# Doubling products in 64x64 tiles with rotated columns, and one projection for mix, decay and beta

**Profile.** One profiled execution on the slowest core, in us unless ns is written; L12 is line 12 of the kernel. 1 busy time (PEld: TensorE's weight loads), 2 busy tenths in 40 slices (PEclk: granted clock), 3 DMA queues, 4 the chain that ended last, 5 costly groups with the idle time before them and its releaser, 6 DMA issues.

```text
span 535.2 us, 14989 instructions; the slowest of 8 cores (527.9 to 535.2 us)
## 1 busy us (share of the span) xinstructions
PE 474.4 (89%) x5611; PEld 351.4 (66%) x5611; DVE 370.3 (69%) x1037; ACT 312.0 (58%) x810; POOL 245.4 (46%) x337
## 2 busy tenths in 40 slices
PE   7898999989988867888888898999999999999964
PEld 6776676766766655654565576776777766867853
DVE  2758668796897689655678657777678687594532
ACT  1776877869896394534553356656556555655401
POOL 1227444464553346657659342463455353454121
PEclk9889999999998599999999899999999999999888
DMA  7773000000000002100000800000000000000000
GB/s 154 165 191 114 29 2 2 2 2 2 2 3 1 4 1 67 41 9 2 2 2 1 322 2 1 2 1 1 3 2 0 4 1 2 1 10 4 11 10 10
DMA packets 18266, 15.87 MB, mean 30 GB/s; under 512 B 9150, under 2 KB 17044, under 8 KB 18196
## 3 DMA queue, kind: packets, MB, share of 16 engines
q1 hardware_dynamic: 17108, 14.65, 9.8%
q10 hardware_dynamic: 1088, 0.27, 0.3%
HBM read 14.40 MB, written 0.52 MB: 28 GB/s over the span
## 4 chain that ended last, share of the span: by engine, by line
PE 33%; issue 12%; POOL 8%; DVE 5%; ACT 2%; POOLq 0%; DVEq 0%; ACTq 0%
PE a_projected L1530 8%; PE a_Q L1654 4%; PE a_Q L1666 4%; PE a_Z L1654 3%; POOL f_rc L2029 2%; PE a_turned L1564 2%; PE a_Q L1618 2%; PE a_turned L1576 2%; PE a_Q L1591 2%; POOL f_qk L2035 1%; PE a_Q L1603 1%; PE a_projected L1541 1%; PE a_Z L1657 1%; POOL a_rn L1131 1%; POOL a_ro L1166 1%
## 5 line engine op out<-in xcount | busy, mean ns | idle before, releaser
L1940 ACT ACTIVATE f_E<-f_masked,f_nmax 128x192 f32<-128x192 f32 (+1 forms) x88 | 38.9, 444 | 15.8 <-DVE f_nmax L1751 15.6
L479 PE MATMUL a_projected<-a_xT,a_wA 128*128 128x256 f32 x160 | 44.4, 419 | 2.3 <-DMA a_wA<-in_Wk_dram 2.2
L1530 PE MATMUL a_projected<-r_wqkv,f_xT 128*128 128x512 f32 x80 | 40.4, 632 | 2.5 <-ACT f_xT L1896 2.5
L2024 POOL TENSOR_TENSOR f_rn<-f_rf,r_nhalf 128x8 f32<-128x8 f32 x24 | 40.2, 1673 | 2.0
L2029 POOL TENSOR_TENSOR f_rc<-f_rc,f_rs 128x512 f32<-128x512 f32 x24 | 30.4, 1268 | 14.2 <-DVE f_rs L1737 13.9
L479 PEld LDWEIGHTS a_projected<-a_xT,a_wA 128*128 128x128 f32 x160 | 30.9, 206 | 8.2 <-DMA a_xT<-in_xT_dram 2.4
L1751 DVE CUSTOM_DVE_ANT_0 f_masked<-r_mask,a_turned 128x192 f32<-128x192 f32 (+1 forms) x88 | 27.1, 349 | 13.0 <-PE a_turned L1564 12.8
L1045 ACT ACTIVATE a_TG<-a_Q 128x512 f32<-128x512 f32 x40 | 24.0, 600 | 18.0 <-PE a_Q L585 17.4
L1904 ACT ACTIVATE f_sq<-a_projected 128x512 f32<-128x512 f32 (+1 forms) x24 | 14.3, 597 | 32.8 <-PE a_projected L1530 27.0
L1530 PE MATMUL a_projected<-f_wqkv,f_xT 128*128 128x512 f32 (+1 forms) x68 | 32.3, 597 | 0.1
L593 PE MATMUL a_Q<-a_TG 128*64 128x128 f32 x160 | 26.7, 292 | 6.2 <-ACT a_G L1047 5.5
(11 more groups left out here) (230 smaller groups left out, 1426.0 us busy)
## 6 DMA issues: line engine op xcount, KB each, us to landing
a_xT<-in_xT_dram SPq DMA_DIRECT2D x8, 256.0 KB, 9.0
r_wqkv<-in_wqkv_dram SPq DMA_DIRECT2D x1, 1536.0 KB, 9.7
f_wqkv<-in_wqkv_dram SPq DMA_DIRECT2D x1, 1536.0 KB
r_w<-in_w_dram SPq DMA_DIRECT2D x1, 1364.0 KB
f_w<-in_w_dram SPq DMA_DIRECT2D x1, 1364.0 KB
r_X<-in_x_dram SPq DMA_DIRECT2D x1, 896.0 KB, 9.4
r_rope<-in_rope_dram SPq DMA_DIRECT2D x1, 896.0 KB, 11.7
r_w<-in_w_dram SPq DMA_DIRECT2D x1, 640.0 KB
```

The source lines that it names most:

```text
L479: mm = pe.matmul(proj.bank(w, x)[:, f * T2:(f + 1) * T2], tile[:, k, :], xT[:, k, tokens], start=(k == 0), stop=(k == 1))
L1530: mm = pe.matmul(bank[rows_in_front(l, w), :], xT[:, k, given_columns(l, w, w * W + 1 - k)], wqkv[l][:, k, part * INNER:(part + 1) * INNER ...
L1940: e = act.activation(E[g % 2][own, j, :], masked[g % 2][own, j, :], ACT.Exp, scale=-1.0, bias=nmax[own, h:h + 1], accum_out=psum_e[own, h: ...
L2024: pool.tensor_tensor(rn[:, part, :], rf[:, part, :], nhalf[:, 0:FH], ALU.pow).then_inc(*rn_ready.by(l, w, part))
```

**Starting point.**

| What | Value |
|---|---|
| median of 3 runs | 536.13 us (534.65 to 537.28) |
| the profiled execution | 537.14 us; span of its slowest core 535.2 us |
| TensorE busy | 474.4 us (89%) |
| TensorE weight loads | 351.4 us (66%), beside the matmuls |
| VectorE / ScalarE / GpSimd busy | 370.3 (69%) / 312.0 (58%) / 245.4 us (46%) |
| mean granted TensorE clock | 0.964 on that core, 0.964 to 0.980 over all |
| copy of the doubling's first products, L1045 and L1047 | 600 and 387 ns |

**Computes.**

```python
q = silu(silu(short_conv(x @ Wq, conv_q)))          # k alike; v = silu(short_conv(x @ Wv, conv_v))
mix_inp = silu(short_conv(x @ Wmix, conv_mix))      # 4 columns, one for each head
beta  = sigmoid(x @ Wb)                             # 4 columns
gamma = sigmoid(x @ Wdec)                           # 4 columns
# delta rule: the inverse of a unit lower triangular matrix for each head and chunk
attn = where(strict_lower, -(k_beta @ k.T), 0); ...  # forward substitution, then + eye
u, w = attn @ v, attn @ k_beta
# state: u_adj = u - w @ S;  o = q @ S + tril(q @ k.T) @ u_adj;  S = S + k.T @ u_adj
# average: s = gamma * s + (1 - gamma) * v
mix = sigmoid(mix_inp + mix_bias)
o = rms_norm((1 - mix) * o_d + mix * ema_out, rms_w)
x = layernorm(x + o @ Wo)
x = layernorm(x + ffn_block(x))                     # two layers
```

**Patch.** Three things change. (1) The columns of the doubling's blocks are ordered so that the two sides lie interleaved and what is written has its two halves rotated next to each other; the second product is done in 64x64 tiles over two row halves, with its output in two PSUM banks, so that the copies are narrower and the subtraction is in two pieces. (2) Mix, decay and beta come from one projection with one 128-column weight matrix that is zero outside the 12 columns. (3) ScalarE takes the tanh of decay and beta rows together, beta is turned by TensorE, and decay rows are spread to 64 channels each by transfers from SBUF to SBUF, queued among the loads. The strings of order are also new, and not shown.

```diff
+DECAY_AT, BETA_AT, MIX_AT = 64, 96, 32
...
-        TG = sb("TG", [P, 4 * P])
-        G1 = sb("G1", [P, 2 * P])
+        TG = sb("TG", [P, 3 * P])
+        G1 = sb("G1", [P, P])
...
-        turned_firsts, second = Q[0][:, 0:2 * P], Q[1][:, 2 * P:4 * P]
-        G_of = [Q[0][:, 2 * P:4 * P], Q[1][:, 0:2 * P]]
+        turned_firsts = Q[0][:, 0:2 * P]
+        G_of = [Q[0][:, 2 * P:3 * P], Q[1][:, 0:P]]
+        second_of = [Q[0][:, 0:P], Q[1][:, P:2 * P]]
...
+        def side_of(tile, d):
+
+            return tile[:].rearrange("p (m d) -> p d m", d=2)[:, d]
...
+        def rotated(tile, d):
+
+            return tile[:].rearrange("p (m d c) -> p m d c", d=2, c=QP)[:, :, d]
+
+        def rows_of_pairs(run, r):
+
+            return run.rearrange("p (c r j) x -> p r c j x", c=2, r=2, j=2)[:, r]
+
+        def by_head(run):
+            return run.rearrange("p (m c) -> p m c", c=QP)
...
-                    pe.wait_ge(decay_folded, 1)
-                yield from project(w, "g", [wdecw[:, :, f * P:(f + 1) * P] for f in range(2)])
+                    pe.wait_ge(heads_placed, 1)
+                yield from project(w, "h", [wH[:]])
...
-                if full(w):
-                    for k in range(2):
-                        pe.matmul(bank[0:AH, T2:2 * T2], wmix[:, k, :], xT[:, k, w * T2:(w + 1) * T2], start=(k == 0), stop=(k == 1))
-                for b in range(2):
-                    for k in range(2):
-                        mm = pe.matmul(bank[:, b * AH:(b + 1) * AH], xT[:, k, w * T2 + b * P:w * T2 + (b + 1) * P], wbeta[:, k, :],
-                                       start=(k == 0), stop=(k == 1))
...
+                pe.wait_ge(*bd_ready(w))
+                turn((w, 1, "beta"), [(b, bd[g][:, of_pair(b)]) for b in range(2)])
...
                     for b in range(2):
-                        pe.transpose(turned_firsts[:, of_pair(b)], firsts(S)[:, of_pair(b)], ident[:])
+                        pe.transpose(turned_firsts[:, of_pair(b)], side_of(S, 0)[:, of_pair(b)], ident[:])
                     for m in range(WH):
-                        to = slice(m % AH * QP, (m % AH + 1) * QP)
+                        c, r, j = m // 4, m // 2 % 2, m % 2
+                        to, at = r * HP + j * QP, c * HP + j * QP
                         for e in range(2):
-                            mm = pe.matmul(G_of[e][to, m * QP:(m + 1) * QP], lower[half(e), m, :],
-                                           seconds(S)[half(e), m * QP:(m + 1) * QP], start=True, stop=True)
+                            mm = pe.matmul(G_of[e][to:to + QP, at:at + QP], lower[half(e), m, :],
+                                           side_of(S, 1)[half(e), m * QP:(m + 1) * QP], start=True, stop=True)
...
-                    for b in range(2):
-                        for e, G in enumerate((TG[:, 2 * P:4 * P], G1[:])):
-                            mm = pe.matmul(second[half(e), of_pair(b)], TG[:, b * P + e * HP:b * P + (e + 1) * HP],
-                                           G[:, of_pair(b)], start=True, stop=True)
+                    for c in range(2):
+                        for r in range(2):
+                            for e, G in enumerate((TG[:, 2 * P:3 * P], G1[:])):
+                                mm = pe.matmul(second_of[r][half(e), c * HP:(c + 1) * HP], TG[half(r), c * P + e * HP:c * P + (e + 1) * HP],
+                                               G[half(r), c * HP:(c + 1) * HP], start=True, stop=True)
...
-                    dve.tensor_tensor(next_order(buffer(g, i + 1), i, 1), as_next(seconds(buffer(g, i)), i),
-                                      as_next(second, i), ALU.subtract).then_inc(*R_ready.by(w, i))
+                    for r in range(2):
+                        made = dve.tensor_tensor(rows_of_pairs(rotated(buffer(g, i + 1), 1), r),
+                                                 rows_of_pairs(by_head(side_of(buffer(g, i), 1)), r),
+                                                 second_of[r].rearrange("p (c j x) -> p c j x", c=2, j=2), ALU.subtract)
+                    made.then_inc(*R_ready.by(w, i))
...
-                dve.wait_ge(*gth_ready(w))
+                dve.wait_ge(spread[g], 16 * AH * (w // 2 + 1))
                 dve.wait_ge(*ema_ready(w - 1, 1))
                 dve.tensor_scalar(gam[:], gth[g][:], 0.5, 0.5, ALU.mult, ALU.add).then_inc(*gam_ready.by(w))
...
-                act.activation(gth[g][:], proj.bank(w, "g")[:].rearrange("p (f k) -> p f k", f=2), ACT.Tanh, scale=0.5)\
-                    .then_inc(*gth_ready.by(w))
+                act.wait_ge(*prod.full(w - 2, 1, "beta"))
+                own = slice(DECAY_AT, BETA_AT + AH)
+                act.activation(bd[g][own, :], proj.bank(w, "h")[own, 0:T2], ACT.Tanh, scale=0.5).then_inc(*bd_ready.by(w))
...
-                    act.activation(TG[:], Q[0][:], ACT.Copy).then_inc(*TG_ready.by(w, i))
+                    act.activation(TG[:], Q[0][:, 0:3 * P], ACT.Copy).then_inc(*TG_ready.by(w, i))
...
-                    pool.tensor_copy(next_order(buffer(g, i + 1), i, 0), as_next(firsts(buffer(g, i)), i)).then_inc(*C_ready.by(w, i))
+                    pool.tensor_copy(rotated(buffer(g, i + 1), 0), by_head(side_of(buffer(g, i), 0))).then_inc(*C_ready.by(w, i))
...
+            def spread_decay(w):
+
+                sp.wait_ge(*bd_ready(w))
+                sp.wait_ge(*inn_ready(w - 2))
+                for h in range(AH):
+                    f, e = h // 2, h % 2
+                    sp.dma_start(gth[w % 2][e * DA:(e + 1) * DA, f, :],
+                                 bd[w % 2][DECAY_AT + h:DECAY_AT + h + 1, :].unsqueeze(1).broadcast_to([1, DA, T2])).then_inc(spread[w % 2], 16)
...
             load_xT(1)
+            load_xT(2)
             load(tables[:], a["tables"], weights, 16)
+            spread_decay(0)
             load_wA(2, "Wq", weights)
...
+            load_xT(3)
+            spread_decay(1)
+            for w in range(4, PAIRS):
                 load_xT(w)
             load(X[:].rearrange("p (w d) -> p w d", d=D), a["x"].rearrange("(w p) d -> p w d", p=P), rows_loaded, 16)
+            spread_decay(2)
             load_small(sp, a, t)
             load_front(sp, a, t)
+            spread_decay(3)
             load_early_rest(sp, a, t)
+            for w in range(4, PAIRS):
+                spread_decay(w)
             ffn["sync"](sp)
```

More of the change, by code:

```diff
@@ L149, in layers @@
         wA = fb("wA", [P, 2, 3 * D])
[L150 to L153, removed]
+        wheads = fb("wheads", [P, 3, 2, AH])
+        wH = fb("wH", [P, 2, P])
         woA = sb("woA", [P, 2, D])
@@ L178, in layers @@
         gate = fb("gate", [P, T2])
+        bd = [fb(f"bd{g}", [P, T2]) for g in range(2)]
         s2 = fb("s2", [P, 4, T2])
@@ L186, in layers @@
         halves = fb("half", [P, 2 * AH])
-        bth = [fb(f"bth{g}", [P, 2 * AH]) for g in range(2)]
         beta = fb("beta", [P, 2 * AH])
@@ L241, in layers @@
         pre_ready = signal("pre", [(w, x) for w in range(PAIRS) for x in ("k", "v") + (("q",) if full(w) else ())])
-        gth_ready = signal("gth", pairs_of)
-        bth_ready = signal("bth", pairs_of)
+        bd_ready = signal("bd", pairs_of)
+        spread = [sem(f"spread{g}") for g in range(2)]
         prem_ready = signal("prem", full_pairs)
@@ L286, in layers @@
             signal(x, outputs) for x in ("xs", "st", "mv", "ve", "rstd", "x"))
-        p_uses = [(w, x) for w in range(PAIRS) for x in (("k", "v", "g", "q", "b") if full(w) else ("k", "v", "g", "b"))]
+        p_uses = [(w, x) for w in range(PAIRS) for x in (("k", "v", "h", "q") if full(w) else ("k", "v", "h"))]
         def p_readers(use):
             w, x = use
[L293 to L296, removed]
+            if x == "h":
+                return [(bd_ready, (w,)), (prem_ready, (w,))]
             return [(pre_ready, use)]
@@ L303, in layers @@
         for w in range(PAIRS):
-            t_uses += [(w, 1, "mix")] if full(w) else []
+            t_uses += [(w, 1, "beta")] + ([(w, 1, "mix")] if full(w) else [])
             t_uses += [(w, b, x) for b in range(2) for x in ("raw", "ve")]
@@ L310, in t_readers @@
             w, b, x = use
+            if x == "beta":
+                return [(beta_ready, (w,))]
             if x == "mix":
@@ L325, in layers @@
         wk_loaded, wv_loaded, taps_loaded, heads_loaded, weights = (sem(x) for x in ("wk", "wv", "taps", "heads", "weights"))
-        decay_folded, folded, zeroed = (sem(x) for x in ("decay_folded", "folded", "zeroed"))
+        heads_placed, folded, zeroed = (sem(x) for x in ("heads_placed", "folded", "zeroed"))
         xT_loaded = [sem(f"xT_loaded{w}") for w in range(PAIRS)]
         rows_loaded = sem("rows_loaded")
-        N_WEIGHTS = 8
+        N_WEIGHTS = 7
         N_FOLDED = 2
@@ L333, in layers @@
         warm_ready = sem("warm")
-        N_ZEROED = 9
+        N_ZEROED = 12
         ORDER_PE = (
[L340 to L346, removed]
```

(105 more changed lines are left out.)

10 lines of the change are left out of this document (2 added, 8 removed).

**Outcome.** Run time went up by 4.1%.

The changed kernel took 558.89 us (median of 5 runs, 558.12 to 568.32), the kernel before beside it 537.28 us (534.65 to 540.68). The ratio is 1.0413, 95% interval 1.0365 to 1.046. The forecast of 526.6 us missed the sign. TensorE was indeed relieved of work, 474.4 to 466.0 us busy, but its share of the span fell from 89% to 83%.

The account below looks back on a forecast made before the run. TensorE, the fullest engine, would be relieved by 22 us, but VectorE, loaded by 6 us, would bound the same stretch; a little under half reaches the end: 536.1 - 9.5 = 526.6 us, range 516 to 537.

Parts of the forecast that it names:

- off the chain: Decay rows through transfers: landing takes some microseconds, but not on the critical chain if the pipeline starts it early enough.
- the change does not touch the part after 280 us: After 280 us only the feed-forward part runs; the change was said not to touch it.
- The doubling term: Second product of each doubling: side-by-side 64x64 tiles take 0.26 us, not 0.59; 0.33 us on 40 levels, 13 us.
- the second subtraction: Doublings on VectorE: one 420 ns subtraction becomes two of about 0.28 us, adding 0.15 us x 40 = 6 us.
- The heads term: Decay, mix and beta projections on TensorE: 4.3 + 4.1 + 4.2 saved, 3.3 added for beta transposes, net 9.3 us.
- the engine next to the limit: Pipeline up to about 240 us: VectorE, 1.4 us of 40 behind TensorE, is loaded by 6 us and bounds the stretch.
- the forecast's counter-case: Decay transfers hold back averages or loads about 2 us per pair, VectorE's pieces lengthen levels: 542 us; slower 0.13.
- a little under half of the relief: Whole kernel: of TensorE's 22 us relief, a little under half reaches the end, 9.5 us off 536.1.

**Why the prediction was wrong.**

The step that failed: the prediction put the decay transfers at nothing, as "off the chain" once they are started early enough. They cost about 17 us. It should have asked how long they hold the DMA engines, and not only when they land.

**The main cause: each decay row is read 64 times from one partition, and that keeps the 16 DMA engines 69 to 81% busy.** A pair's 256 KB crossed at 26 GB/s in about 9 us. With nothing changed but the source of the same transfers, 64 different rows in place of one, each landed in 2.0 us in place of 8.1, and the kernel took 541.9 us in place of 558.9. With each transfer cut to a single row it took 541.7. So 17 of the 21.6 us lost (by the ratios to the kernel before, 3.4 of 4.1%) are the repeated reading of one row, and neither the number of transfers, nor their bytes, nor their place in the queue.

The Trainium skill, "SBUF — State Buffer", section "Door 1: The DMA port swizzle", has DMA bandwidth into and out of SBUF go by the ports that a transfer's partitions reach, 27.2 GB/s each, and puts partitions 64 to 67, where the four decay rows lie, on one port. The trace agrees: 26 GB/s. By that figure, as an estimate, 256 KB take 9.6 us. Whether it is the port or the single row was not told apart: the source with 64 rows changed both.

**How it reached the end.** An engine waited for the transfers only once: for the first pair VectorE stood for 7.2 us on every core, and TensorE behind it for 6 to 7 us; on the slowest core gamma was made at 25.4 us, where it was made at 19.2 us with the 64-row source. Later it came by a longer way. While a spread holds the DMA engines at 81% busy and 27 GB/s, TensorE runs dry: 1.32 us busy of 5, with a gap of 3.66 us in the middle of a row of matmuls. Then its granted clock drops from 2.4 to 1.2 GHz for nearly 10 us. With the 64-row source the gap and the drop behind that spread are both absent.

What TensorE most likely waits for in such a gap is its own instructions. In the traces of all kernels here it stands still 38 times for over 2.5 us between 40 and 290 us (10 times in the changed kernel, never in the kernel before), and in every one of the 38 a 16 KB packet of the instruction queue comes through within the gap, and TensorE goes on 1.2 to 1.8 us after that packet is through. In the gap above the packet started at 108.2 us, right behind the last packet of the spread; the one before it had come at 94.9. How much this costs is seen between cores. On core 7 of the changed kernel, which had no such gap, the first copy into the transposed y, in the feed-forward part, comes 5.8 us later than in the kernel before. On core 4, with three gaps of 12.0 us in sum, it comes 24.2 us later. No run changed the instruction packets alone, so this link of the chain rests on the traces.

**The second cause was not in the prediction at all: the orders of the feed-forward pieces.** The forecast had said that the change does not touch the part after 280 us. Its instructions are untouched, but their order on each engine is not. The new order alone, put into the kernel before, gave 543.2 us beside 539.2, a ratio of 1.0081, which is 4 us. The old order, put into the kernel with one-row transfers, took its ratio to the kernel before from 1.0065 to 0.9989, again 4 us. The traces divide the loss in the same way. In the median over the eight cores, the first copy into the transposed y comes 18.1 us later than before (293.5 and 311.7 us), and from there to the last one it takes 4.6 us longer (216.3 and 220.9 us): 22.7 us, beside 21.6 measured. With the 64-row source the first copy is back at 293.5 us.

**The doubling term, 13 us of relief at 0.33 us a level from a second product in 64x64 tiles, was mis-sized.** The new doublings alone, put into the kernel before, gave 538.2 us beside 538.2, ratio 0.9993. The product was priced by another product of 64-column matmuls that held the chain for 0.26 us; that row has 8 records where the new product has 16, because each product written in the program shows as two. In place, the product holds the chain for 0.46 us against 0.59, so 0.13 us, or, as an estimate, 5 us over 40 levels. Against that stand costs of the layout, of which only one was in the prediction: the second subtraction (420 to 2 x 280 ns on VectorE, 0.14 us a level, as forecast), the masking (522 to 629 ns, 32 times) and the weight loads of the interleaved side (149 to 206 ns).

**The heads term, 9.3 us of relief from one projection for mix, decay and beta, was too small, and it brought nothing visible either.** Its prices were read over 60 to 280 us, which leaves out half of the decay and beta matmuls: over the whole run the decay projection occupied 17.7 us, beta 9.0 and mix 4.1. The one projection occupies 8.8 and the turned beta 3.5, so the relief was 18.5 us. Yet with both losses removed and all of this relief in place the kernel was at 0.9989 of before. Where it went stays open; three places are seen, and none was tried by itself:

- TensorE's granted clock was lower wherever TensorE had been relieved. The median over the cores, in the runs that the ratios count, is 0.971 in the kernel before, 0.961 with the doublings alone, 0.958 with cheap transfers and 0.955 with the old feed-forward order as well. With the new feed-forward order alone, which relieves nothing, it stayed at 0.972. As an estimate, 0.016 of 535 us is up to 9 us of TensorE at full clock.
- A gap of TensorE of 3 to 11 us lies between 53 and 71 us on most cores of the kernels with cheap transfers, and it too ends behind a late instruction packet. It falls among the loads of the feed-forward part. The first large one of those is issued behind the third spread in the same queue, at 40 to 44 us in place of 26, since the queue first has to wait for that pair's tanh.
- The pieces of the mixing layer also have a new order in every kernel with the one projection, and no run tried it alone.

**What held.** VectorE was rightly named as the engine next to the limit, the cost of its second subtraction was right, and the forecast's counter-case, transfers that hold back the averages and the loads, was the right place to look. It was priced at 542 us, with about 2 us lost in every pair; the transfers held the DMA engines for about 9 us a pair, and after the first pair the loss came through TensorE and not through the averages. That a little under half of the relief would reach the end rested on no row; as measured, next to nothing reached it.

**What to carry to other kernels.**

A transfer between rows of SBUF is priced by the rows it reads as well as by its bytes: before a broadcast from one partition replaces matmuls, divide its bytes by the rate that such a source reaches, here 26 GB/s, and look for what else uses the DMA engines in that time. Latency that a pipeline hides is not the same as occupancy: an "off the path" transfer that keeps the DMA engines busy can hold back an engine's instructions too: here the next packet of them came through only behind the transfer. And where a change comes with new orders of the instructions, the part of the kernel that it "does not touch" needs a measurement of its own.

**What was not expected of the hardware.**

- 256 KB read as 256 packets of 1 KB from four rows: about 9 us at 26 GB/s with the DMA engines 69 to 81% busy; the same packets from 64 rows each: 2.4 us, at up to 213 GB/s.
- All 38 gaps of TensorE of over 2.5 us between 40 and 290 us had a 16 KB packet of the instruction queue come through within them, and TensorE went on 1.2 to 1.8 us behind it.
- A gap of TensorE costs more than its length: behind a stretch with 1.32 us busy of 5, the granted clock was 0.50 and 0.53 in the next two stretches of 5 us, though TensorE was 4.39 and 5.00 us busy in them.
- A weight load of 128x128 fp32 whose columns lie two elements apart took 206 ns where the contiguous one took 149.
